# Attention and experts on one core: the order of the first two batches' loads, turns and plane copies

### Which function is being tuned?

```python
def apply_rope(x):
    cos, sin = ...                      # of position times frequency
    return x * cos(emb) + rotate_half(x) * sin(emb)

q = (x @ q_w.T + q_b) ; k = (x @ k_w.T + k_b) ; v = (x @ v_w.T + v_b)
q = apply_rope(q) ; k = apply_rope(k)
probs = softmax(q @ k.T * Dh ** -0.5)            # per head
x = layernorm(x + (probs @ v) @ out_w.T + out_b)
p = sigmoid(x @ gate_w.T) ; w, idx = top_k(p, 2) ; w = w / sum(w)
y = silu(x @ gate_e) * (x @ up_e) @ down_e       # e in idx, weighed by w
out = layernorm(x + y)
```

### What was edited?

- The constants are stored with cosines and sines first and loaded in two transfers; the loads at the start are in another order.
- q, k and v projections read x transposed from one ring of four slots, loaded once a batch, in place of two rings of two slots that were loaded separately.
- For batches 0 and 1 the k projection goes to a part of `ps_score`, without the wait for the bank; k is turned and split by DVE; and the six copies of k's high planes are issued by ACT's queue.
- The constant rows of `stacks` are filled by POOL, not DVE; the other setup of DVE and POOL, and the projection of the v bias, move to iteration 2.
- The experts' first weights come in eight pieces, not four, at iterations 0 and 4 to 7, and the pad rows in eight pieces at iterations 5 to 12, not one at iteration 2; both are issued behind the iteration's plane copies.

```diff
-for _name, _n in (("ident", P), ("before", P), ("cos", S), ("sin", 2 * S), ("expert", E),
+for _name, _n in (("cos", S), ("sin", 2 * S), ("ident", P), ("before", P), ("expert", E),
                   ("upto", E * E), ("first", E), ("base", E), ("place", 2), ("lower", 1), ("answer", TILES)):
     CONST[_name] = (_at, _at + _n)
     _at += _n
 NCONST = _at
+ROTATION = 3 * S
...
-        xT_qk = sb("xT_qk", [P, 2, KC, S])
-        xT_v = sb("xT_v", [P, 2, KC, S])
+        xT_b = sb("xT_b", [P, 4, KC, S])
...
-        WGU_AT = (0, 0, 4, 5)
+        WGU_AT = (0, 0, 0, 0, 4, 5, 6, 7)
+        PADS_AT = range(5, 13)
+        BY_DVE = (0, 1)
+        BY_ACT = (0, 1)
...
+        def stack_plane(engine, b, j, l):
+            engine.wait_ge(s_high[j], b + 1)
+            if l:
+                engine.wait_ge(s_rope[j], ROPE * b + 3 + l)
+            for half in range(2):
+                for n in range(3 - l):
+                    at = half * PAIRS + (PAIR_AT[l] + n if j else PAIR_AT[n] + l)
+                    engine.dma_start(stacks[at:QROWS:2 * PAIRS, b % 3, j], planes[:, b % 2, 2 * j + half, l, :]
+                                     ).then_inc(s_stack[b % 3], 16)
+        def part(b, j):
+            return ps_score[:, b, 0:2].rearrange("p c t -> p (c t)") if b in BY_DVE and j else unit(f"qk{j}")
...
-            sp.dma_start(xT_qk[:, 0], xT_c[:, :, 0:S]).then_inc(s_xqk[0], 16)
             sp.dma_start(wqk[:], wqkT.rearrange("(c p) n -> p c n", p=P)).then_inc(s_wqk, 16)
+            sp.dma_start(xT_b[:, 0], xT_c[:, :, 0:S]).then_inc(s_xT[0], 16)
             sp.dma_start(bqk_sb[:], bqk).then_inc(s_wqk, 16)
-            sp.dma_start(cst[:], const).then_inc(s_const, 16)
+            sp.dma_start(cst[:, 0:ROTATION], const[:, 0:ROTATION]).then_inc(s_rot, 16)
+            sp.dma_start(xT_b[:, 1], xT_c[:, :, S:2 * S]).then_inc(s_xT[1], 16)
+            sp.dma_start(cst[:, ROTATION:], const[:, ROTATION:]).then_inc(s_const, 16)
...
-            def stack_plane(b, j, l):
...
             for i in range(ITERATIONS):
-                u = i % 2
-                if runs(i + 1, 0):
-                    if i >= 1:
-                        sp.wait_ge(filled["qk1"], i)
-                    sp.dma_start(xT_qk[:, 1 - u], xT_c[:, :, (i + 1) * S:(i + 2) * S]).then_inc(s_xqk[1 - u], 16)
-                if runs(i, 1):
+                if i >= 1 and runs(i + 1, 0):
                     if i >= 3:
                         sp.wait_ge(filled["vv"], i - 2)
-                    sp.dma_start(xT_v[:, 1 - u], xT_c[:, :, (i - 1) * S:i * S]).then_inc(s_xv[1 - u], 16)
-                if i == 2:
-                    sp.dma_start(xs_dram[E * CAP:, :], pads[E * P:, :]).then_inc(s_padded, 16)
-                for n, at in enumerate(WGU_AT):
-                    if at == i:
-                        chunk, e = n // 2, (n % 2) * (E // 2)
-                        sp.dma_start(wgu[:, chunk, e:e + E // 2],
-                                     gup[e:e + E // 2, chunk * P:(chunk + 1) * P, :].rearrange("e p f -> p e f")
-                                     ).then_inc(s_experts, 16)
+                    sp.dma_start(xT_b[:, (i + 1) % 4], xT_c[:, :, (i + 1) * S:(i + 2) * S]).then_inc(s_xT[(i + 1) % 4], 16)
                 if runs(i, 1):
                     if i >= 4:
                         sp.wait_ge(s_score, 8 * (i - 3))
                     for l in range(3):
-                        stack_plane(i - 1, 0, l)
+                        stack_plane(sp, i - 1, 0, l)
                 if runs(i, 3):
                     if i >= 4:
                         sp.wait_ge(s_xb, i - 3)
                     sp.dma_start(xn[:], x_t[:, (i - 3) * ST:(i - 2) * ST, :]).then_inc(s_xn, 16)
                 if runs(i, 1):
-                    for l in range(3):
-                        stack_plane(i - 1, 1, l)
+                    for l in range(1 if i - 1 in BY_ACT else 0, 3):
+                        stack_plane(sp, i - 1, 1, l)
+                for n, at in enumerate(WGU_AT):
+                    if at == i:
+                        chunk, e = n // 4, (n % 4) * (E // 4)
+                        sp.dma_start(wgu[:, chunk, e:e + E // 4],
+                                     gup[e:e + E // 4, chunk * P:(chunk + 1) * P, :].rearrange("e p f -> p e f")
+                                     ).then_inc(s_experts, 16)
+                if i in PADS_AT:
+                    n = DEAD * P // len(PADS_AT)
+                    a = (i - PADS_AT[0]) * n
+                    sp.dma_start(xs_dram[E * CAP + a:E * CAP + a + n, :], pads[E * P + a:E * P + a + n, :]).then_inc(s_padded, 16)
...
-            pool.wait_ge(s_const, 16)
-            pool.tensor_copy(x1[:, :, D], c("answer")).then_inc(s_setup_pool, 1)
-            pool.tensor_copy(running16[:, 0], c("first")).then_inc(s_running, 1)
+            pair = float(np.array([0x3F803F80], np.uint32).view(np.float32)[0])
+            k_rows = stacks[QROWS:P, :, 1].rearrange("p a h t -> p a (h t)").bitcast(F32)
+            pool.wait_ge(s_setup_pool, 3)
+            pool.memset(k_rows, pair).then_inc(s_setup_pool, 1)
...
+            pool.wait_ge(s_setup_pool, 4)
+            pool.wait_ge(s_rot, 16)
             for i in range(ITERATIONS):
                 if runs(i, 1):
                     split(i - 1, 0)
+                if i == 2:
+                    pool.wait_ge(s_const, 16)
+                    pool.tensor_copy(x1[:, :, D], c("answer")).then_inc(s_setup_pool, 1)
+                    pool.tensor_copy(running16[:, 0], c("first")).then_inc(s_running, 1)
                 if runs(i, 6):
                     running_sums(i - 6)
                 if runs(i, 4):
                     residual(i - 4)
-                if runs(i, 1):
+                if runs(i, 1) and i - 1 not in BY_DVE:
                     split(i - 1, 1)
...
-                if runs(i, 0):
+                if runs(i, 0) and i not in BY_DVE:
                     turn(i, 1)
...
-                    nc.scalar.activation(rope_b[:, 2 * j + 1 - half, :], unit(f"qk{j}")[:, half * S:half * S + S],
+                    nc.scalar.activation(rope_b[:, 2 * j + 1 - half, :], part(b, j)[:, half * S:half * S + S],
...
+                            if i - 1 in BY_ACT:
+                                stack_plane(act, i - 1, 1, 0)
...
-            V_.memset(ones16[:], 1.0).then_inc(s_setup, 1)
-            pair = float(np.array([0x3F803F80], np.uint32).view(np.float32)[0])
-            k_rows = stacks[QROWS:P, :, 1].rearrange("p a h t -> p a (h t)").bitcast(F32)
-            V_.memset(k_rows, pair).then_inc(s_setup, 1)
-            dve.wait_ge(s_const, 16)
-            V_.tensor_copy(before16[:], c("before")).then_inc(s_setup, 1)
-            dve.wait_ge(s_wqk, 32)
-            dve.wait_ge(s_w, 16 * N_W_DMA)
-            dve.wait_ge(s_setup_pool, 4)
...
+            def setup():
+                V_.memset(ones16[:], 1.0).then_inc(s_setup, 1)
+                dve.wait_ge(s_const, 16)
+                V_.tensor_copy(before16[:], c("before")).then_inc(s_setup, 1)
+            def turn(b, j):
+                two = slice(2 * j, 2 * j + 2)
+                dve.wait_ge(s_swap[j], 2 * b + 2)
+                V_.tensor_tensor(rope_b[:, two], rope_b[:, two], c("sin").rearrange("p (c t) -> p c t", c=2),
+                                 ALU.mult).then_inc(s_rope[j], 1)
+                dve.wait_ge(s_cos[j], 2 * b + 2)
+                dve.wait_ge(s_rope[j], ROPE * b + 1)
+                V_.tensor_tensor(rope_a[:, two], rope_a[:, two], rope_b[:, two], ALU.add).then_inc(s_rope[j], 1)
+            def split(b, j):
+                two = slice(2 * j, 2 * j + 2)
+                dve.wait_ge(s_high[j], b + 1)
+                V_.tensor_tensor(rope_b[:, two], rope_a[:, two], planes[:, b % 2, two, 0], ALU.subtract).then_inc(s_rope[j], 1)
+                dve.wait_ge(s_rope[j], ROPE * b + 3)
+                V_.tensor_copy(planes[:, b % 2, two, 1], rope_b[:, two]).then_inc(s_rope[j], 1)
+                dve.wait_ge(s_rope[j], ROPE * b + 4)
+                V_.tensor_tensor(planes[:, b % 2, two, 2], rope_b[:, two], planes[:, b % 2, two, 1],
+                                 ALU.subtract).then_inc(s_rope[j], 1)
...
+            dve.wait_ge(s_wqk, 32)
+            dve.wait_ge(s_rot, 16)
             for i in range(ITERATIONS):
-                if i == 1:
+                if i - 1 in BY_DVE:
+                    split(i - 1, 1)
+                if i in BY_DVE:
+                    turn_cos(i, 0)
+                    turn_cos(i, 1)
+                    turn(i, 1)
+                if i == 2:
+                    setup()
                     dve.wait_ge(s_bias, 1)
-                    V_.tensor_tensor(bo_sb[:], ps_max[:, 0, 0, :], bo_sb[:], ALU.add).then_inc(s_bo, 1)
+                    V_.tensor_tensor(bo_sb[:], ps_score[:, 1, 2, :], bo_sb[:], ALU.add).then_inc(s_bo, 1)
...
-                wait_bank(pe, i, name)
+                if not (b in BY_DVE and name == "qk1"):
+                    wait_bank(pe, i, name)
```

(52 more changed lines are left out.)

### What does the profiler show before the change?

The page is one execution under the profiler, slowest core; times in us unless marked ns, Lnnn a source line. Parts: engine busy times, 40 slices in busy tenths (PEclk is TensorE's granted clock), DMA queues, the critical chain, the costliest instruction groups (busy, mean ns, idle before and its releaser), DMA issues.

```text
span 643.0 us, 13627 instructions
## 1 busy us (share of the span) xinstructions
PE 557.5 (87%) x3976; PEld 424.0 (66%) x3976; DVE 381.2 (59%) x1082; ACT 339.2 (53%) x723; POOL 379.5 (59%) x465
## 2 busy tenths in 40 slices
PE   5377899999999999999999999723999999996993
PEld 3245676777677667677767666412888888885882
DVE  4155576877778787787777765332455555552331
ACT  1204657766765776676677557420455555530233
POOL 3845556778777877877877533541255555553232
PEclk8667899999999999999999989957899999999998
DMA  9374555355344435434533450116455555554952
GB/s 295 112 236 125 161 135 176 96 143 143 102 130 140 130 114 143 137 101 141 140 100 109 134 182 26 50 42 181 126 165 162 163 163 158 165 149 160 382 204 98
DMA packets 101463, 93.55 MB, mean 145 GB/s; under 512 B 8672, under 2 KB 92000, under 8 KB 101088
## 3 DMA queue, kind: packets, MB, share of 16 engines
q1 hardware_dynamic: 93648, 72.41, 38.0%
q0 software_dynamic: 6912, 18.95, 9.5%
q10 hardware_dynamic: 832, 1.32, 0.7%
HBM read 44.08 MB, written 27.36 MB: 111 GB/s over the span
## 4 chain that ended last, share of the span: by engine, by line
PE 64%; ACT 9%; DVE 9%; issue 6%; SPq 5%; DMA 3%; POOL 3%; ACTq 0%; POOLq 0%; DVEq 0%
PE ps_score L1032 11%; PE ps_unit L918 8%; PE ps_score L892 7%; PE ps_max L904 6%; PE ps_unit L939 5%; PE ps_unit L1046 5%; PE ps_unit L961 5%; PE ps_unit L924 4%; DVE negmax L665 3%; PE ps_score L1024 3%; SPq L302 3%; ACT x L539 2%; PE ps_score L1060 2%; DVE attn L692 2%; ACT probs L491 2%
## 5 line engine op out<-in xcount | busy, mean ns | idle before, releaser
L665 DVE TENSOR_REDUCE negmax<-ps_max 128x2 f32<-128x512 f32 x256 | 170.0, 685 | 60.1 <-PE ps_max L904 59.8
L491 ACT ACTIVATE probs<-ps_score 128x1024 f32<-128x1024 f32 x128 | 130.5, 1023 | 57.1 <-PE ps_score L892 51.5
L465 POOL DMA_INDIRECT ys_dram<-planes,answer_i x80 | 77.0, 962 | 72.5 <-issue 44.8
L904 PE MATMUL ps_max<-stacks 96*128 96x256 bf16 x512 | 101.5, 283 | 14.2 <-DMA stacks<-planes 11.4
L395 POOL DMA_INDIRECT xs_dram<-x,slot_i x64 | 63.5, 992 | 39.0 <-DVE slot_i L716 22.4
L1032 PE MATMUL ps_score<-wgu,V 128*128 x320 | 84.3, 387 | 0.0
L403 POOL TENSOR_TENSOR rope_b<-rope_b,cst 128x512 f32<-128x512 f32 x32 | 40.7, 1272 | 66.8 <-ACT rope_b L500 66.8
L892 PE MATMUL ps_score<-stacks 98*128 98x256 bf16 x512 | 78.3, 276 | 0.7 <-ACT probs L491 0.7
L918 PE MATMUL ps_unit<-xT_qk,wqk 128*128 128x256 f32 x256 | 67.4, 410 | 12.8 <-ACT rope_b L500 7.5
L904 PEld LDWEIGHTS ps_max<-stacks 96*128 96x128 bf16 x512 | 47.6, 100 | 43.9 <-DVE negmax L665 15.2
L939 PE MATMUL ps_unit<-probs,V 128*32 128x256 f32 x1024 | 69.7, 390 | 2.0 <-ACT rope_b L500 1.7
(11 more groups left out here) (143 smaller groups left out, 966.1 us busy)
## 6 DMA issues: line engine op xcount, KB each, us to landing
stacks<-planes SPq DMA_DIRECT2D x384, 64.0 KB
probs<-xs_dram SPq DMA_DIRECT2D x80, 129.0 KB, 2.2
xT_qk<-in_xT SPq DMA_DIRECT2D x16, 256.0 KB, 2.8
wgu<-in_gup SPq DMA_DIRECT2D x4, 1024.0 KB
xT_v<-in_xT SPq DMA_DIRECT2D x16, 256.0 KB, 2.8
xn<-in_x SPq DMA_DIRECT2D x16, 256.0 KB
stacks<-ys_dram SPq DMA_DIRECT2D x3, 1024.0 KB, 11.7
wgu<-ys_dram SPq DMA_DIRECT2D x3, 1024.0 KB, 13.8
```

Source lines behind the costliest of these rows:

```text
L465: pool.indirect_dma_start(out=ys_dram, out_offset=bass.IndirectOffsetOnAxis(ap=answer_i[:, u4:u4 + 1], axis=0), in_=yb[:, u4, :], in_offse ...
L491: nc.scalar.activation(probs[:, slot], ps_score[:, pair % 2], ACT.Exp, scale=SCALE).then_inc(s_exp, 1)
L665: V_.tensor_reduce(negmax[:, :, h // 8, h % 8], ps_max[:, h % 2], X, ALU.max, negate=True).then_inc(s_red, 1)
L904: mm = T.matmul(ps_max[:, head % 2, qt, :], stacks[0:QROWS, b % 3, 0, head, qt * P:(qt + 1) * P], stacks[0:QROWS, b % 3, 1, head, :], star ...
```

### How fast was the old version?

| | |
|---|---|
| time, median of 3 | 646.96 us (646.81 to 647.31) |
| the profiled execution: its own time | 644.86 us |
| its span | 643.0 us |
| TensorE busy (matmuls) | 557.5 us, 87% |
| DVE, ACT, POOL busy | 381.2, 339.2, 379.5 us |
| TensorE busy in the first 50 us | 27.3 us |
| TensorE busy from 120 to 200 us | 76.5 of 80 us |
| copies of planes to `stacks` | 384 of 64 KB, all on the sync queue |

### What was expected?

The prediction took the sync queue's issues of plane copies to bound the ramp: first maxima 6.3 us earlier and the second wait of 3.4 us gone make 9.7, plus 1.3 from the clock, 11 us: 636.0 us, between 631.5 and 641.5.

### What happened to the run time?

The kernel now needs 1.7% less time.

The changed kernel took 635.95 us (median of four executions, 634.43 to 637.12), against 646.88 us of the kernel before in the same series: ratio 0.983, 95% interval 0.9808 to 0.9852, so 10.9 us less. The predicted time was 636.0 us.

The account below looks back on a forecast made before the run.

Parts of the forecast that it names:

- the sync queue's issues set the first maxima, and six copies fewer on it pay: Ramp, batch 0: 24 issues of 0.67 us bound the kernel; six of them moved to ACT's queue save 4.0 us.
- the first maxima 6.3 us earlier: Batch 0: first maxima near 28.4 us, from copies starting 2.3 us earlier and 4.0 us of issues moved to ACT's queue.
- The start of the copies: Batch 0: first high plane 2.3 us earlier, as k's projection and the cosine products no longer wait for earlier steps.
- DVE's part of k brings the earlier start: Ramp: k's products end near 12.0 us instead of 14.4; DVE's splitting is ready before the sync queue asks; 2.3 us earlier.
- the second wait of 3.4 us goes: TensorE before batch 1's maxima: 18 issues end near 40 us, land by 42, iteration 2 runs to about 45; 3.4 us saved.
- the pads in pieces: Iteration 5 on: TensorE is busy nearly throughout; pads in pieces leave that as it is and the gain is kept.
- 1.3 us from the clock in iteration 3: Without idle time the clock may stay at 2.4 GHz; 2 to 3 us possible, 1.3 counted as batch 2's copies land just in time.
- nothing is gained or lost behind the ramp: From iteration 5 on TensorE is busy nearly throughout; pads in pieces and x loaded once change nothing, the gain is kept.
- the feared 0.8 us more per batch: Counter-case: the new queue order delays each of 16 batches by 0.8 us, giving back 12.8 us: 649 us; slower 0.04.

### Why the prediction hit the time, and which of its steps missed

The main cause of the 10.9 us is that the copies of the planes of the first two batches no longer hold TensorE up as long: the first maxima (TensorE's first use of batch 0's copies) start at 30.22 instead of 34.73 us, 4.5 us earlier, and the second wait, 3.43 us for batch 1's copies, is gone. Less 0.4 us that iteration 3 gives back (a wait of 1.08 us for ACT's copied maxima shows where the longer one had covered it, and the rest of the iteration is some 0.65 us shorter), that is the 7.5 us by which the profiled execution leads from iteration 3 to iteration 13; at the end of the span it is 7.7. The other 3.2 us of the medians are not located: the profiled executions were a short one of the kernel before (644.86 us, median 646.85) and the longest of the changed kernel (637.12, median 635.95).

- *Right: the sync queue's issues set the first maxima, and six copies fewer on it pay.* With the six put back on it, everything else as changed, the first maxima came at 32.64 instead of 30.22 us, and the kernel took 638.54 us, 2.6 more. The Trainium skill's page "DMA: Bandwidth & Descriptors" says, under "Rules for kernel authors", that spreading transfers over issuing engines adds no bandwidth and "only saves sequencer issue time"; the trace agrees on the issue time, with 18 issues in 12.95 us in place of 24 in 16.17.
- *Too large: the first maxima 6.3 us earlier.* They came 4.5 us earlier. The start of the copies moved by 1.97 us, not 2.3. Eighteen issues took 12.95 us, not 12.1. And the last copy took 2.48 us to land, not 1.8, while ACT's six copies of batch 1 were in flight: with those six back on the sync queue the landing took 1.67 us and the first maxima came at 28.83 us. Part of the miss is this one execution: with only the pads put back, which changes nothing up to there, the copies started at 14.52 us, 18 issues took 12.45 us, the landing took 2.10 us, and the first maxima came at 29.07 us, 5.7 us earlier than before.
- *Right in the trace, not resolved in the time: DVE's part of k brings the earlier start.* With k turned by POOL again, in the shared bank, the copies started at 15.56 us in one kernel and 17.35 us in another (which had all copies on the sync queue too), as k's first projection took 1.99 or 3.78 us (why is open); with DVE's part they started at 14.52 to 14.79 us. But with POOL in its place and ACT's six copies kept the kernel took 635.59 us, the same within its spread (631.94 to 637.44): in its profiled execution TensorE's last projection filled the idle time up to 29.80 us, and iteration 3 ran at the upper clock.
- *Right, but not the only cause: the second wait of 3.4 us goes.* The prediction put it down to the earlier and fewer copies of batch 1, and that is enough: with all else changed and the pads put back in one transfer, no wait for copies returned and the time was 635.01 us. What it overlooked is that the pads' 2 MB transfer had made most of this wait. It counted the pads in pieces as neutral, since it looked only at the iterations that they move to, and it had the sign before it: batch 1's 24 issues took 18.53 us and batch 0's 16.17. With the pads alone moved in the kernel before, the issues took 15.97 us, the second wait fell to 0.81 us, and the kernel took 641.64 us, 5.2 less. Each removes the wait or most of it without the other, so the two gains do not add.
- *Not decided: 1.3 us from the clock in iteration 3.* In the profiled execution it gave nothing: the granted clock fell to the lower level (1.2 GHz) at 48.6 us, after TensorE had been idle 1.08 us for the copied maxima, and once more near 60 us, after 1.74 us of idle time, and the iteration took 21.51 us (24.51 before, less the wait of 3.43, and 0.4 more). In three profiled executions of kernels with parts of the change undone it stayed at 2.4 GHz, with idle times of 0.95 to 1.08 and of 1.74 us there as well, and the iteration took 18.93 us, 2.6 less. One of these was of the changed kernel with only the pads put back. In two others the iteration took 20.46 and 20.47 us. So the same idle time was followed by a fall in one execution and not in another, and the term was nothing in one and 2.6 us in another. The mean granted clock of one kernel varies as well, from 0.934 to 0.945 over executions of the kernel before. The Trainium skill's page "TensorE: Matmul & The Clock Gate", in "Part 1: The HAM clock gate", says that the moment of a transition varies between runs of one kernel, as the monitor runs free of the program; these traces agree that it varies, but do not show how often each case comes.
- *Right: nothing is gained or lost behind the ramp.* The lead is 7.49 us at iteration 3 and at iteration 13, so the feared 0.8 us more per batch did not come. The single ring of x and the weights in pieces leave the loop as it was. With k's two parts undone the kernel took 639.89 us against 641.64 with only the pads moved; these 1.75 us, for the ring, the weights and the order of the loads together, are not resolved, as the two ranges overlap (638.08 to 642.76 and 640.42 to 643.44).

That the number was hit to 0.1 us is luck. In the profiled pair the terms of the forecast, 11 us, come to 7.5: the first wait 1.8 us less, the second 0.4 less, the clock 1.3 less. The medians hold 3.2 us that this pair does not have. The execution with only the pads put back led by 10.64 us in iteration 3, with the first maxima 5.7 us earlier and the clock up, so the forecast's terms do occur together; how often is not known.

### What carries over to other kernels?

When a burst of small copies on one queue feeds the engine that sets the end, count its issues, and compare the time of like bursts: one that takes longer than its twin, as here by 2.4 us, may have something large ahead of it, and moving that behind the burst may be worth as much as spreading the work over other engines. Where two measures remove the same wait, test each alone before keeping both; here the second set of copies on ACT's queue, and the turning by DVE, could each be left out at no cost that four executions resolve (both left out together was not tried).

### What did the runs show of the hardware?

A transfer of 2 MB within the chip's memory ahead of 64 KB copies on the same queue slows not its own issue (0.67 us) but that of copies behind it: four of them took 0.77 to 1.68 us instead of 0.61, the first of them 3.4 us behind it. With the transfer moved away, 24 issues took 15.97 us instead of 18.53.

Two-input operations of DVE and POOL on SBUF delay each other. Timeline of DVE in the changed kernel, the same operation twice, and then of POOL:

```profile
14.77 0.69 DVE L682 TENSOR_TENSOR rope_a<-rope_a,rope_b 128x512 f32<-128x512 f32 x1
...
23.97 1.56 DVE L682 TENSOR_TENSOR rope_a<-rope_a,rope_b 128x512 f32<-128x512 f32 x1
```

```profile
14.84 1.63 POOL L422 TENSOR_TENSOR rope_b<-rope_a,planes 128x512 f32<-128x512 f32 x1 [0.73 <-ACT planes L523]
...
23.46 1.52 POOL L416 TENSOR_TENSOR rope_a<-rope_a,rope_b 128x512 f32<-128x512 f32 x1
...
25.72 1.15 POOL L422 TENSOR_TENSOR rope_b<-rope_a,planes 128x512 f32<-128x512 f32 x1 [0.73 <-ACT planes L523]
```

DVE's second starts while POOL's of 23.46 us runs and ends at 25.53 us, 0.55 us after POOL's. The other way round, POOL's subtraction started at 14.84 us, while DVE's ran, and took 1.63 us; the same at 25.72 us, with none of DVE's running at its start, took 1.15. The Trainium skill's page "SBUF — State Buffer", in the section "SBUF: two separate sides", calls the port pair that the two engines share an exclusive lock, not a split of bandwidth; the trace agrees roughly: held until POOL's end at 24.98 us and then 0.69 us long, DVE's would have ended at 25.67 us, and it ended at 25.53.
